# Two cross attentions whose keys and queries are projected once and laid out by DMA, with scores as 32-row tiles

### What is the reference?

```python
q = _split_heads(query @ Wq.T + bq, B)              # first cross attention ("x0")
k = _split_heads(key @ Wk.T + bk, B)
v = _split_heads(value @ Wv.T + bv, B)
scores = jnp.einsum('bhqd,bhkd->bhqk', q, k) / math.sqrt(16)
scores = jnp.where(mask[:, None, :, :] == 0, -1e9, scores)
out = jnp.einsum('bhqk,bhkd->bqhd', jax.nn.softmax(scores, axis=-1), v)
...
q = (queries @ Wq + bq).reshape(B, Lq, 16, 16)      # second ("x1"); k, v likewise from the context
A = jax.nn.softmax(jnp.einsum('blhe,bshe->bhls', q, k) / 4, axis=-1)
out = jnp.einsum('bhls,bshd->blhd', A, v).reshape(B, Lq, 256) @ Wo + bo
...
x = _layernorm(x + _L0_attn_ref(x, ...))            # stages a0, x0, f0, a1, x1, f1 of the kernel
x = _layernorm(x + _L0_xattn_ref(x, ctx, ctx, mask, ...))
x = _layernorm(x + _L0_ffn_ref(x, ...))
x = _layernorm(x + _L1_attn_ref(x, ...))
x = _layernorm(x + _L1_xattn_ref(x, ctx, ctx, ...))
x = _layernorm(x + _L1_ffn_ref(x, ...))
```

### Which lines change?

In both cross attentions each head is projected once (two groups of 128 columns). ScalarE writes the upper part of keys and queries with the bias, VectorE (keys) and GpSimd (queries) the lower part, and SyncE's DMAs copy them inside SBUF into rows of 32-row groups, upper and lower alternating. A matmul of `maxima` and of `scores` then reads 32 rows, one head; four heads' scores go to four banks (2 to 5), all of which every step uses. The maxima are transposed to four rows, negated by ScalarE and put into the lower queries by a DMA. The mask's penalties are laid out by DMA in 32-row groups and added in the first stage by 16 more matmuls a step. ScalarE keeps the values, and their bias is added after the attention. Samples are handled one at a time, unrolled, with the projections two samples ahead and spread between the score steps. The diff is cut to what acts on the two stages.

```diff
+                    def mask_rows(s):
+                        sp.wait_ge(*((sem("x_pens"), s) if s else (sem("x_turns"), 1)))
+                        for j in range(4):
+                            sp.dma_start(xa["mrows"][32 * j:32 * j + TURN], mask[:, s, 0:PW].rearrange("(t i) k -> i t k", t=4)).then_inc(sem("x_mrows"), 16)
+                    def keys(s):
+                        sp.wait_ge(sem("x_kL"), 2 * s + 2)
+                        if s >= s0 + 3:
+                            sp.wait_ge(sem("x_sp"), 6 * (s - 2))
+                        for to, i, n in (("k2", 0, 0), ("k2", 1, 1), ("k3", 0, 0)):
+                            for e in range(2):
+                                sp.dma_start(xa[to][s % 3][i::2, e::2].bitcast(F32), xa["ks"][n][64 * e:64 * e + 64].bitcast(F32)).then_inc(sem("x_" + to), 16)
...
+                    def max_rows(s, gp):
+                        sp.wait_ge(sem("x_mr"), 2 * s + gp + 1)
+                        sp.dma_start(xa["q2"][s // 2 % 2][1::32, 2 * gp:2 * gp + 2, s % 2].bitcast(F32), xa["mr"][:, gp].bitcast(F32)).then_inc(sem(f"x_m{gp}"), 16)
...
+                    for n in range(3):
+                        nc.gpsimd.memset(xa["k3"][n][:].bitcast(F32), 1.0).then_inc(sem("x_set"), 1)
+                    for n in range(2):
+                        nc.gpsimd.memset(xa["q2"][n][:].bitcast(F32), 0.0).then_inc(sem("x_set"), 1)
+                    nc.gpsimd.memset(xa["v"][:], 1.0).then_inc(sem("x_set"), 1)
+                    if l == "x0":
+                        nc.gpsimd.memset(xa["mrows"][:], 0).then_inc(sem("x_mzero"), 1)
...
-                        for u in range(G4):
-                            n = 4 * b + u
-                            act.wait_ge(sem("x_kp"), 8 * xi + n + 1)
-                            act.wait_ge(sem("x_pd"), AHEAD + 16 * xi + K_DONE[n])
-                            nc.scalar.activation(xa["kt"][:, n % 2, 0:NK], PB[:, unit_bank(2 + 7 * b + u), 0:NK], ACT.Identity, scale=col("lo"),
-                                                 bias=lobk[:, int(l[1]), u:u + 1]).then_inc(sem("x_kt"), 1)
...
+                    def upper_keys(s, m, bank):
+                        act.wait_ge(sem("x_kp"), 2 * s + m + 1)
...
+                        nc.scalar.activation(xa["ks"][0][:, m], PB[:, bank, 0:NK], ACT.Identity, bias=bx[:, 2 * int(l[1]) + 1, m:m + 1]).then_inc(sem("x_kH"), 1)
...
-                        act.wait_ge(sem("x_pd"), AHEAD + 16 * xi + 2)
-                        for j in range(4):
-                            rr = slice(32 * j, 32 * j + 32)
-                            nc.scalar.activation(xa["q1"][rr, b, :, j], xa["qs"][rr, :, S * b:S * b + S], ACT.Copy).then_inc(sem("x_q1"), 1)
...
+                            nc.scalar.activation(xa["qs"][:, m], PB[:, bank, NQ * m:NQ * m + ST], ACT.Identity, bias=bq[:, int(l[1]), m:m + 1],
+                                                 scale=XD ** -0.5).then_inc(sem("x_qs"), 1)
...
+                        nc.scalar.activation(flat(xa["qst"][0][:]), flat(xa["qs"][:]), ACT.Copy).then_inc(sem("x_qH"), 1)
...
+                    def max_rows(s, gp):
+                        act.wait_ge(sem("x_msp"), 2 * s + gp + 1)
...
+                        nc.scalar.activation(xa["mr"][:, gp].rearrange("p g q -> p (g q)"), PB[0:4, 7, 0:2 * S], ACT.Copy, scale=-1.0).then_inc(sem("x_mr"), 1)
+                    def exponentials(s, n):
+                        gp, c = n // 3, n % 3
+                        act.wait_ge(sem("x_sp"), 6 * s + n + 1)
...
+                        nc.scalar.activation(xa["p"][0:CHUNK[c], c, gp].rearrange("p j g q -> p j (g q)"), PB[0:CHUNK[c], 2:6, 0:200],
+                                             ACT.Exp).then_inc(sem("x_exp"), 1)
...
-                    def masks(i, chain):
...
-                        mf = xa["mraw"][:].bitcast(F32)
-                        link(nc.vector.tensor_scalar(mf, xa["mraw"][:], 0.0, None, ALU.not_equal), chain)
-                        link(nc.vector.tensor_reduce(xa["many"][:], mf[:, :, 0:S2], AX.X, ALU.max), chain)
-                        for b in range(2):
-                            nc.vector.tensor_scalar(xa["dany"][:, b], ident[0:S, 0:S], xa["many"][:, b:b + 1], XD ** -0.5, ALU.mult,
-                                                    ALU.mult).then_inc(sem("x0_dany"), 1)
...
-                            for u in range(G4):
-                                if u % 2 == 0:
-                                    dve.wait_ge(sem("x_qp"), 2 * xi + u // 2 + 1)
-                                src, bq = PB[:, unit_bank(u // 2), NQ * (u % 2):NQ * (u % 2) + ST], col(f"{l}q", u)
-                                if l == "x0":
-                                    ins = nc.vector.scalar_tensor_tensor(xa["qs"][:, u], src, bq, xa["qsc"][:], ALU.add, ALU.mult)
-                                else:
-                                    ins = nc.vector.tensor_scalar(xa["qs"][:, u], src, bq, XD ** -0.5, ALU.add, ALU.mult)
...
-                        for u in range(G4):
-                            n = 2 + 7 * b + u
-                            dve.wait_ge(sem("x_kt"), 8 * xi + 4 * b + u + 1)
-                            nc.vector.scalar_tensor_tensor(xa["k2"][:, b, u, 0:NK], PB[:, unit_bank(n), 0:NK], col(f"{l}k", u),
-                                                           xa["kt"][:, (4 * b + u) % 2, 0:NK].bitcast(F32), ALU.add, ALU.subtract).then_inc(sem("x_pd"), 1)
...
-                        for c in range(3):
-                            n = 2 + 7 * b + 4 + c
-                            dve.wait_ge(sem("x_vps"), 6 * xi + 3 * b + c + 4)
-                            nc.vector.tensor_tensor(
-                                xv[0:CHUNK[c], b, c, :, 0:XD], PB[0:CHUNK[c], unit_bank(n), 0:D].rearrange("p (h d) -> p h d", h=XH),
-                                rowv(f"{l}v", D, CHUNK[c]).rearrange("p (h d) -> p h d", h=XH), ALU.add).then_inc(sem("x_pd"), 1)
...
-                                ins = nc.vector.scalar_tensor_tensor(
-                                    xa["q2"][rr, b, :, j], xa["q2"][rr, b, :, j].bitcast(F32), cols[rr, COLS["hi"]:COLS["hi"] + 1],
-                                    PB[rr, 6 + b, 0:G4 * S].rearrange("p (g q) -> p g q", g=G4), ALU.mult, ALU.subtract)
...
+                    def lower_keys(s, m, bank):
+                        dve.wait_ge(sem("x_kH"), 2 * s + m + 1)
+                        nc.vector.scalar_tensor_tensor(xa["ks"][1][:, m], PB[:, bank, 0:NK], bx[:, 2 * int(l[1]) + 1, m:m + 1],
+                                                       xa["ks"][0][:, m].bitcast(F32), ALU.add, ALU.subtract).then_inc(sem("x_kL"), 1)
...
+                    def maxima(s, heads):
+                        for h in heads if s < s0 + B else ():
+                            dve.wait_ge(sem("x_mp"), 16 * s + h + 1)
+                            sc, at = PB[0:S, h % 2, 0:S2], xa["mx"][:, s % 2, h:h + 1]
...
+                                ins = nc.vector.tensor_tensor_reduce(xa["masked"][:, h % 2], sc, xa["pen"][:, s % 3, 0:S2], 1.0, -3e38,
+                                                                     ALU.add, ALU.max, at)
+                            else:
+                                ins = nc.vector.tensor_reduce(at, sc, AX.X, ALU.max)
+                            ins.then_inc(sem("x_mx"), 1)
...
+                    def maxima(s, heads):
+                        for h in heads if s < s0 + B else ():
+                            if h == 0:
+                                pe.wait_ge(sem("x_k2"), 64 * (s + 1))
+                                pe.wait_ge(sem("x_q1"), 64 * (s // 2 + 1))
+                            if s > s0 or h >= 2:
+                                pe.wait_ge(sem("x_mx"), 16 * s + h - 1)
+                            rr = slice(32 * (h % 4), 32 * (h % 4) + 32)
+                            nc.tensor.matmul(PB[0:S, h % 2, 0:NK], xa["q1"][s // 2 % 2][rr, h // 4, s % 2], xa["k2"][s % 3][rr, h // 4],
+                                             start=True, stop=True).then_inc(sem("x_mp"), 1)
+                    def max_rows(s, gp):
+                        pe.wait_ge(sem("x_mx"), 16 * s + 8 * gp + 8)
+                        free(7, "x_mr", 2 * s + gp + 1)
+                        for g in range(2):
+                            h = 8 * gp + 4 * g
+                            ins = nc.tensor.matmul(PB[0:4, 7, S * g:S * g + S], xa["mx"][:, s % 2, h:h + 4], identR[0:S, 0:S], start=True, stop=True)
+                        ins.then_inc(sem("x_msp"), 1)
...
+                    def scores(s, n, k):
+                        gp, c = n // 3, n % 3
+                        size, gr, slot = CHUNK[c], 2 * gp + k, s // 2 % 2
+                        kc = slice(P * c, P * c + size)
+                        if k == 0:
+                            if n == 0:
+                                pe.wait_ge(sem("x_k3"), 32 * (s + 1))
+                                pe.wait_ge(sem("x_q2"), 32 * (s // 2 + 1))
+                                if l == "x0":
```

(150 more changed lines are left out.)

741 lines of the change are left out of this document (372 added, 369 removed).

### Where does the old version spend its time?

The page is one execution under the profiler, slowest core; times in us unless marked ns, Lnnn a source line. Parts: engine busy times, 40 slices in busy tenths (PEclk is TensorE's granted clock), DMA queues, the critical chain, the costliest instruction groups (busy, mean ns, idle before and its releaser), DMA issues.

```text
span 1058.7 us, 17486 instructions
## 1 busy us (share of the span) xinstructions
PE 890.2 (84%) x6564; PEld 788.6 (74%) x6564; DVE 685.4 (65%) x1311; ACT 371.6 (35%) x610; POOL 384.8 (36%) x241
## 2 busy tenths in 40 slices
PE   3997389898996969999866999887998989868994
PEld 3887368787875959999855867776786867668994
DVE  3775667777673262877667766545777878437886
ACT  3433234444443441454111222222444535313331
POOL 2321323313133422242044586985314142223431
PEclk9977679999997879999978999998798999869998
DMA  6100100001003210211000000011001000021110
GB/s 205 38 0 1 42 12 31 16 29 42 0 1 105 80 40 1 81 41 40 1 30 0 2 1 0 1 54 36 5 27 31 1 0 0 2 60 30 47 43 31
DMA packets 6918, 31.95 MB, mean 30 GB/s; under 512 B 740, under 2 KB 740, under 8 KB 5736
## 3 DMA queue, kind: packets, MB, share of 16 engines
q1 hardware_dynamic: 6318, 28.48, 8.5%
q10 hardware_dynamic: 542, 2.68, 0.8%
HBM read 30.33 MB, written 0.82 MB: 29 GB/s over the span
## 4 chain that ended last, share of the span: by engine, by line
PE 64%; DVE 16%; issue 8%; ACT 6%; POOL 4%; DMA 1%; DVEq 0%; POOLq 0%; ACTq 0%
PE PB L1324 36%; PE PB L1479 5%; PE PB L1709 4%; PE PB L1519 3%; ACT q L629 3%; PE PB L1502 3%; PE PB L1690 3%; PE PB L1505 1%; PE PB L1504 1%; DVE kg L1208 1%; POOL q L397 1%; PE PB L1508 1%; DVE msc L1038 1%; DVE stats L787 1%; PE PB L1341 1%
## 5 line engine op out<-in xcount | busy, mean ns | idle before, releaser
L397 POOL TENSOR_TENSOR q<-qs,q 32x400 fp32r<-32x400 f32 x64 | 70.9, 1107 | 241.4 <-ACT q L629 237.8
L1479 PE MATMUL PB<-k,q 128*100 128x362 f32 x256 | 97.9, 390 | 28.2 <-DVE msc L1038 12.1
L637 ACT ACTIVATE xp<-PB 128x800 f32<-128x800 f32 (+1 forms) x96 | 80.2, 837 | 97.3 <-PE PB L1505 49.7
L1479 PEld LDWEIGHTS PB<-k,q 128*100 128x100 f32 x256 | 45.3, 177 | 55.9 <-DVE msc L1038 19.9
L1034 DVE CUSTOM_DVE_ANT_0 masked<-PB,pen 100x361 f32<-100x361 f32 x128 | 67.1, 534 | 29.9 <-PE PB L1479 29.6
L1140 DVE TENSOR_TENSOR hL<-h,hH 128x400 fp32r<-128x400 f32 x64 | 62.8, 994 | 23.5 <-ACT hH L692 23.5
L1324 PE MATMUL PB<-xH,slotH 128*128 128x256 f32 (+3 forms) x168 | 54.3, 323 | 25.0 <-DVE xL L875 13.8
L621 ACT ACTIVATE kt<-PB,lobk,cols 128x362 fp32r<-128x362 f32 x64 | 41.8, 653 | 89.6 <-PE PB L1324 86.0
L1038 DVE TENSOR_REDUCE msc<-PB 100x1 fp32r<-100x361 f32 x128 | 65.8, 531 | 11.1 <-PE PB L1479 10.3
L1502 PE MATMUL PB<-q,k 128*128 128x400 f32 (+1 forms) x192 | 71.3, 371 | 1.1 <-DVE q L1049 0.9
L467 POOL TENSOR_TENSOR vp<-a1v,rows 100x4096 f32<-100x4096 f32 x8 | 68.5, 8558 | 1.8 <-ACT a1v L721 1.8
(11 more groups left out here) (296 smaller groups left out, 2661.1 us busy)
## 6 DMA issues: line engine op xcount, KB each, us to landing
f0raw<-we_dram SPq DMA_DIRECT2D x8, 1024.0 KB, 4.9
craw<-ctxT_dram SPq DMA_DIRECT2D x6, 768.0 KB, 4.4
f1raw<-wf_dram SPq DMA_DIRECT2D x12, 384.0 KB, 3.2
wraw<-ctxT_dram SPq DMA_DIRECT2D x2, 768.0 KB, 4.3
wraw<-wa_dram SPq DMA_DIRECT2D x2, 768.0 KB, 5.0
wraw<-wx_dram SPq DMA_DIRECT2D x2, 768.0 KB, 4.3
wraw<-wx_dram SPq DMA_DIRECT2D x2, 640.0 KB, 3.8
mraw<-mask_dram SPq DMA_DIRECT2D x4, 300.0 KB
```

The costliest lines, as they stand in the source:

```text
L397: nc.gpsimd.tensor_tensor(xa["q2"][rr, b, :, j], xa["qs"][rr, :, S * b:S * b + S], xa["q1"][rr, b, :, j].bitcast(F32), ALU.subtract).then_ ...
L637: nc.scalar.activation(xa["p"][0:CHUNK[c], c, 8 * gp:8 * gp + 8].rearrange("p (a h) q -> p a (h q)", a=2), PB[0:CHUNK[c], bank:bank + 2, 0 ...
L1479: nc.tensor.matmul(o, xa["q1"][:, b, h // 4, h % 4], xa["k2"][:, b, h // 4, 0:NK], start=True, stop=True).then_inc(sem("x_mp"), 1)
```

### How fast was the old version?

| | |
|---|---|
| time, median of 3 executions | 1057.67 us (1055.55 to 1062.13) |
| the profiled execution: its own time, its span | 1060.52 us, 1058.7 us |
| mean granted TensorE clock | 0.904 of full speed |
| busy share: PE, PEld, DVE, ACT, POOL | 84%, 74%, 65%, 35%, 36% |
| chain that ended last: PE, DVE, issue, ACT, POOL, DMA | 64%, 16%, 8%, 6%, 4%, 1% |
| DMA issues, time to landing: 384 KB, 768 KB from HBM | 3.2 us, 4.4 us |
| VectorE on projected keys (L1009), ScalarE on them (L621): each x64 | 595 ns, 653 ns |
| GpSimd on queries (L397), x64 | 1107 ns |
| stage x0, first projection wait to the f0 weights; stage x1, likewise | 116.7 to 339.3 us; 724.1 to 939.2 us |

### What did the forecast say?

The prediction took TensorE's order to bound both cross attentions, VectorE close behind. It summed 40 + 56 = 96 us less, took back 28, and reached 1058 - 68 = 990 us, range 935 to 1045.

### Faster or slower?

New time over old: 1.0573, so slower.

The kernel became slower: 1118.54 us, median of 4 (1115.07 to 1121.38), against 1056.61 us. The ratio is 1.0573, 95% interval 1.0540 to 1.0607. The profiled execution took 1117.07 us with a span of 1115.3 us, where 1058.7 us stood before; its mean granted TensorE clock is 0.817 (0.904 before).

What follows compares the result with a forecast made beforehand.

Steps and rivals of the forecast that it cites:

- The expected gain: Both cross attentions: 20 us a sample in x0, 18 in x1, for 25 before; over eight samples each, 96 us less.
- TensorE needs about 15 us a sample after: Both cross attentions: after fewer key and query matmuls and cheaper scores, TensorE needs about 15 us a sample, VectorE 14.
- Short score matmuls go at 28 ns if row tiles overlap: Scores of x0 and x1: 192 or 96 short matmuls, overlapping like the small value matmuls, take 5.4 or 2.7 us.
- the slow way that the prediction named: Scores: no row-tile overlap, some 70 ns each; 29 us a sample in x0, 26 in x1, kernel 1100 us; slower: chance 0.10.
- a granted clock below 0.97: Both stages: a granted TensorE clock under the earlier 0.97, counted within the 28 us taken back, without its own size.
- 20 and 18 us a sample in the bodies: Steady samples: x0 takes 20 us and x1 18, where a sample took 25 before.
- The waits that the forecast allowed for: Score steps: shared banks make matmuls and exponential alternate, handovers about 2 us a step, 12 a sample; DMA copies add a few.
- 28 us for everything outside the bodies: Both stages: 28 us taken back for longer fill and drain, with keys, queries and maxima through serial DMAs, and a lower clock.

### Why was the prediction wrong?

Forecast were 990 us, 68 us less; measured were 1118.54 us, 62 us more. The expected gain was 96 us in the two bodies (a body is the part of a cross attention, x0 or x1, from its first exponential to its last), with 28 taken back for the rest. In the trace the bodies took 11.5 us more than before and everything else 45 us more.

The main cause is in two parts. **The gain of the bodies was given back, most of it by TensorE's clock.** The granted clock fell from 0.97 and 0.95 to 0.77 and 0.76. An estimate from busy time times granted clock splits it: at the clocks of before, TensorE would have been busy 38 and 39 us less in the two bodies; the lower clocks took back 31 and 28 us of that, and more idle time 22 and 7. With short, narrow score matmuls (32 rows by 100 columns) the clock can fall even while TensorE is busy: a gapless stream of them went to 0.50. In x0 it was lowest where no full-array projections are left among them, in the last two samples, 0.56 for 1.00 before and 40.7 us for 23.9; the first samples of x0 and x1 were low too, 0.61 and 0.51 for 1.00 before, at a cost of 2 and 3 us. **The loss came from the change's supporting work, in the order of other engines**: four waits, whose undoing by order alone took the kernel from 1118.54 to 1081.69 us, 37 us. (By the trace the places concerned gave back 47 us, while x1's unchanged body, at a granted clock of 0.67 in that execution, was 12.5 us longer.)

- *TensorE needs about 15 us a sample after, where it was busy 22.5 (also a step that failed).* The prediction's own terms take 2.0 us of keys, 0.7 of queries and 1.4 or 1.9 of scores from 22.5 us, which leaves 18.4 in x0 and 17.9 in x1; the some 3 us between that and 15 have no term. What was measured fits the terms and not the 15: by the estimate above the work fell by 4.7 and 4.8 us a sample, and busy time in the bodies was 18.8 and 17.6 us a sample. So with the clock of before and no added idle time the bodies would have gained 77 us at most, not 96.
- *Short score matmuls go at 28 ns if row tiles overlap (right at the full clock only).* In a stream of their own they took 27 ns at a granted clock of 1.00 and 53 ns at 0.50; in the kernel, 56 ns of busy time. Row tiles do overlap: 362 columns took 42 ns with 32 rows in four tiles, 163 ns with 128 rows. So the slow way that the prediction named (no overlap, some 70 ns each, 1100 us for the kernel) is not what happened; its price and its time came near by luck, and its 29 and 26 us a sample did not.
- *The clock (the step that failed most).* The prediction put "a granted clock below 0.97" among the 28 us taken back for both stages; it alone took back some 59 us in the bodies, by the estimate above. With the waits already taken out, 14 full matmuls a sample, thrown away, raised the bodies' clocks from 0.79 and 0.67 to 0.87 and 0.84 and made the kernel 20.3 us faster (1081.69 to 1061.38). About half of that may be x1's body, which was 9.5 us longer in the kernel compared with than in another with the same code there; x0's body took 5.9 us less. Taking the mask out of x0's scores, less work and fewer waits, lowered the clock to 0.61 and returned only 8 us of the body. A stream of the 32x100 matmuls without any wait lost the clock, so waits are not needed for it. The shape of the score matmuls alone does not settle it either: moving their columns twice, a form that kept 1.00 in a stream, left the bodies at 0.77 and 0.79 and the kernel at 1122.47 us.
- *What the Trainium skill says of it.* "TensorE: Matmul & The Clock Gate", section "What's actually happening", has the clock set by how busy TensorE has been, at 1.2 or 2.4 GHz. The trace agrees on the two levels (0.50 and 1.00). On "busy", as the trace counts it, it differs: 36.3 us at a busy share of 100% were granted 0.50, and the measurement decides. "TensorEngine Tiling (Array Packing)", section "Performance Considerations", puts about 60 cycles of overhead on a matmul, at 2.4 GHz 25 ns by an estimate from that figure; the streams come near it, with 27 ns for 100 columns and 28 ns for 200 over four row tiles.
- *20 and 18 us a sample in the bodies (missed).* They took 23.3 and 20.5 us, for 21.5 and 20.9 before. The 25 us that the forecast counted from are those of a pair in the middle of a stage; the last two samples of x0, without projections, took only 23.9 us together before, and the whole body 171.8 us where eight times 25 are 200. The waits that the forecast allowed for were about right in size: TensorE's idle time, 36 us in x0's body and 23 in x1's, is 4.5 and 2.9 us a sample, near the 5 and 3 by which the forecasts exceed their 15 us of work. About 10 us of it was one order: GpSimd's penalty rows, 5.1 us, stood before the norm's step, VectorE waited for the norm, and TensorE for VectorE. With the norm first x0's body fell from 186.4 to 176.4 us.
- *28 us for everything outside the bodies (too small, and in the wrong places).* The trace has 45 us. x0's fill added 1 us, though 7 us of it were one more order wait. a0, which the sum left out, added 14.7: its first VectorE work waited for eight small DMAs of bias columns issued behind weight loads, and with that wait moved to x0 they came back. a1's last pair added 10.9, as GpSimd waited there for a second weight piece, and 64 matmuls behind it ran at 0.50 (13.96 us for 7.37); with the first piece moved to the first pair, the pair took 17.6 us, as before. x1's fill added 11.0 and the two drains 7.6; 4.7 of the fill came back with the weight pieces, and the rest was not taken apart.

What stays open: which mix of shapes and idle time sets the clock in a body, as all the other forms tried in streams of their own were granted 1.00, and x0's last two samples, at 0.56, had TensorE both at short matmuls and idle 27% of the time; why the same x1 code got 0.76, 0.73 and 0.67 in three kernels; and how much the bodies would gain at a clock held at 1.00 without added work. With the four orders and 14 full matmuls a sample the kernel took 1061.38 us, 1.0037 times the kernel before (1.0014 to 1.0061): no run made the change a gain. With more fill, 34 matmuls a sample, the clock reached 0.88 and TensorE began to wait for the DMAs of keys and maxima (8.3 us in x1's body for 0.3), so the rest would not all come back.

### What carries over to other kernels?

Splitting full-array matmuls into short 32-row ones can give back in clock what it saves in work: multiply a stage's busy time by its granted clock before and after, look at the clock sample by sample, and test the new form as a stream of its own first. Where the clock is low, some full matmuls put into idle time can pay for themselves, here 25 us of work for 10 to 20 us less time. Add up the terms of a forecast again before its range is set: here some 3 us a sample, 50 us in all, stood in the sum without a term. And a restructured stage can lose as much in the stages around it: a small load, or one more weight piece, is worth only the place it has in the order of the engine that waits for it.

### What did the runs show of the hardware?

- The granted clock fell to 0.50 in a gapless stream of 32x100 matmuls and was still 0.50 for the first 4.6 us of full matmuls behind it; 32x200 and 32x362 streams kept 1.00.
- Matmuls of four row tiles into four banks overlap about fourfold at 362 columns (42 for 163 ns) and are held by a floor of 27 to 28 ns at 100 and 200 columns.
- GpSimd's compare-and-multiply of 1456 int32 columns took 5.1 us, 3.5 ns a column, where its float32 subtraction of 768 took 1.81 us, 2.4 ns a column.
